# Attention of a vision transformer layer on pairs of images, with transposed scores

## What was changed

Phase one works on pairs of images, 12 steps a pair (six pairs of heads for each image). q and k are projected transposed (channels on partitions, the 396 tokens of a pair in the free dimension), and rotated and split in that layout. 24 DMAs a pair bring the high and low parts into the stacked layout that the scores read (three blocks of 16 a head). Scores are taken once with queries on partitions, for the maxima alone, and again, nine steps later, with keys on partitions; two more rows of the stacked operands carry the negated maxima (high and low part) and ones, and one exponential takes two heads out of PSUM. GpSimd zeroes the masked entries of the diagonal blocks. h goes to DRAM between embedding and residual and comes back. The bias of v is folded into that of the output projection; those of q and k are added on VectorE. The listing is cut to these parts.

```diff
-        parts = sb("parts", [128, 2, 2, H, 4, HD], F32R)
-        partsT = sb("partsT", [128, PAIRS, 2, T], F32R)
-        masked = sb("masked", [128, 3, T0 + T])
-        probs = sb("probs", [128, 4, T0 + T])
-        probsT = sb("probsT", [128, 6, T + T1])
+        qk = [sb(f"qk{c}", [128, 2, PAIRS, N2], F32R) for c in range(3)]
+        junk = sb("junk", [128, 2, T0 + T])
+        probsT = sb("probsT", [128, 4, 2, T + T1])
+        ps_s = [ctx.enter_context(nc.psum_tensor(f"ps_s{e}", [128, 512], F32)) for e in range(2)]
+        ps_t = ctx.enter_context(nc.psum_tensor("ps_t", [128, 2, 512], F32))
...
+            def m_rows(image):
+                m, (pair, a) = image_no(image), image
+                sp.wait_ge(s_m_lo, m + 1)
+                to = qk[buffer_of(pair)]
+                for e in range(2):
+                    for n, source in enumerate((m_high, m_low)):
+                        row = 64 * e + 3 * HD + n
+                        sp.dma_start(to[row:row + 1, 0, :, a * T:(a + 1) * T].bitcast(F32),
+                                     source[e:H:2, :].bitcast(F32)).then_inc(s_m[a], 16)
+            def qk_blocks(pair):
+                sp.wait_ge(s_lo, pair_no(pair) * 3 + 3)
+                after(sp, s_st, pair_no(pair) * 24 - 48)
+                to = qk[buffer_of(pair)]
+                for u in range(2):
+                    for e in range(2):
+                        for w, blocks in enumerate(((high, high, low), (high, low, high))):
+                            for b, source in enumerate(blocks):
+                                j, row = 4 * w + 2 * u + e, 64 * e + HD * b
+                                sp.dma_start(to[row:row + HD, w, u:PAIRS:2, :].bitcast(F32),
+                                             source[j:128:8, :, :].bitcast(F32))\
+                                    .then_inc(s_qk[buffer_of(pair)][u], 16)
+            def steps(pair):                                        # SyncE
+                for a in range(2):
+                    if image_live(image(pair, a, -1)):
+                        m_rows(image(pair, a, -1))
+                    if image_live(image(pair, a, 6)) and not first(image(pair, a, 6)):
+                        load_x(image(pair, a, 6))
+                    if image_live(image(pair, a, -3)):
+                        spill_h(image(pair, a, -3))
+                    if image_live(image(pair, a, -2)):
+                        load_h(image(pair, a, -2))
+                    if image_live(image(pair, a, 4)):
+                        store_h(image(pair, a, 4))
+                if pair_live(later(pair, 1)):
+                    qk_blocks(later(pair, 1))
...
+            def mask(image, p):                                     # GpSimd
...
+                for rows, first_col, width in ((T0, 0, T0), (T1, T, T1)):
+                    block_of = probsT[0:rows, at, :, first_col:first_col + width]
+                    op = pool.affine_select(block_of, block_of, [[0, 2], [1, width]], ALU.is_ge, zero, base=0,
+                                            channel_multiplier=-1)
+                op.then_inc(s_mask, 1)
...
+            def qk_project(pair, t):                                # TensorE
...
+                products = ((w_hi, 0, 0), (w_lo, 0, 0), (w_hi, 1, 1), (w_lo, 1, 1), (w_hi, 2, 2))
+                for e, (w, slab, k) in enumerate(products):
+                    mm = pe.matmul(ps_a[:, 0:N2], w[:, slab, of], zT[:, k, :],
+                                   start=(e == 0), stop=(e == len(products) - 1))
+            def scores(image, p):
...
+                if a == 0 and p < 2:
+                    pe.wait_ge(s_qk[c][p], (uses_before(pair) + 1) * 192)
+                after(pe, s_max, i * H + 2 * p)
...
+            def scores_T(image, p):
...
+                if p == 0:
+                    pe.wait_ge(s_m[a], pair_no(pair) * 64 + 64)
+                after(pe, s_exp, i * PAIRS + p)
+                col = a * T
+                for rows, at, to in ((T0, 0, slice(0, T)), (T1, T0, slice(T, T + T1))):
+                    for e in range(2):
+                        r = slice(64 * e, 64 * e + 3 * HD + 2)
+                        mm = pe.matmul(ps_t[0:rows, e, to], qk[c][r, 1, p, col + at:col + at + rows],
+                                       qk[c][r, 0, p, col + at:col + T], start=True, stop=True)
...
+            def exps(image, p):                                     # ScalarE
+                n = image_no(image) * PAIRS + p
+                act.wait_ge(s_st, n * 2 + 2)
+                after(act, s_pv, image_no(image) * G + p // 2 - 1)
+                act.activation(probsT[:, p_slot(image, p), :, :], ps_t[:, :, 0:T + T1], ACT.Exp, scale=SCALE)\
+                    .then_inc(s_exp, 1)
...
-            def probs_transpose(i, k):
-            def parts_transpose(m, p):
-            def probs_copy(i, k):
-            def parts_copy(m, p):
```

More of the change, by code:

```diff
@@ L37 @@
 P = T - NCLS
-LATE = 5
 EPS = 1e-5
@@ L81, in after, with over_pairs @@
     engine.wait_ge(sem, count)
[L84 to L91, removed]
+def over_pairs(engine, steps, begin=-3):
+    for r in range(begin, 2):
+        steps((0, r))
+    with engine.Fori(0, 9) as g:
+        for r in range(2, 5):
+            steps((g, r))
+    for r in range(29, 34):
+        steps((0, r))
 def phase_one(nc, ident, dram, spill, next_weights, s_w):
@@ L198, in phase_one @@
         s_wo = sem("s_wo")
+        s_res = [sem(f"s_res{a}") for a in range(2)]
         s_h1 = sem("s_h1")
-        s_spill = sem("s_spill")
+        s_spill = [sem(f"s_spill{a}") for a in range(2)]
+        patch, cls, h0 = spill
         early = [(embed, dram["embed_a"]), (embed_pos, dram["embed_b"])]
[L203 to L227, removed]
+        consts = [(w_raw, dram["wqkv"]), (ident, dram["ident"]), (bias, dram["bias_qk"]), (cos, dram["cos"]),
+                  (sin, dram["sin"]), (mask0, dram["mask0"]), (mask1, dram["mask1"]),
+                  (bias_v, dram["bias_v"]), (wo[0:HF], dram["wo"][0:HF]), (wo[HF:], dram["wo"][HF:])]
+        PRESETS = 3 + 3 * 4 + 9
         block = ctx.enter_context(nc.Block())
@@ new lines, in tile_rows, with store_h, load_h @@
+            def tile_rows(dst, m, t):
+                at, n = TILES[t]
+                return dst[bass.ds(m * T + at, n), :]
+            def store_h(image):
+                m, a, c = image_no(image), image[1], buffer_of(image[0])
+                sp.wait_ge(s_h0, m * 2 + 2)
+                for t, (at, n) in enumerate(TILES):
+                    sp.dma_start(tile_rows(h0, m, t), h[c][0:n, a, t, :]).then_inc(s_h0_out[c], 16)
+            def load_h(image):
+                m, a = image_no(image), image[1]
+                pair = image[0]
+                after(sp, s_spill[a], pair_no(pair) * 48)
+                if a == 0:
+                    sp.wait_ge(s_h0_out[buffer_of(pair)], (uses_before(pair) + 1) * 64)
+                for t, (at, n) in enumerate(TILES):
+                    sp.dma_start(hres[0:n, a, t, :], tile_rows(h0, m, t)).then_inc(s_res[a], 16)
@@ L258, in _ @@
                 sp.dma_start(to[:], dram[source]).then_inc(s_w, 16)
[L259 to L266, removed]
+            sp.wait_ge(s_preset, PRESETS)
+            over_pairs(sp, steps)
+            for a in range(2):
+                sp.wait_ge(s_spill[a], 48 * B // 2)
@@ L278, in _, with rstd_of @@
+            for c in range(3):
+                pool.memset(qk[c][:, 1, :, :].bitcast(F32), 1.0).then_inc(s_preset, 1)
+                pool.memset(v[c][:, :, :, :, 0:HD], 0.0).then_inc(s_preset, 1)
+                pool.memset(v[c][:, :, :, :, HD:HD + 1], 1.0).then_inc(s_preset, 1)
+                pool.memset(v[c][:, :, :, :, HD + 1:VC], 0.0).then_inc(s_preset, 1)
             pool.wait_ge(s_preset, PRESETS)
-            def rstd_of(m):
+            zero = pool.to_reg(0.0)
+            def rstd_of(image):
+                m, a = image_no(image), image[1]
@@ new lines, in steps @@
+            def steps(pair):
+                following = later(pair, 1)
+                for s in range(2 * PAIRS):
+                    a, p = divmod(s, PAIRS)
+                    if s in ROPE_SUM_AT and pair_live(following):
+                        rope_sum(following, ROPE_SUM_AT[s])
+                    i, k = softmax_at(pair, a, p)
+                    if image_live(i):
+                        mask(i, k)
+                    if s in ROPE_LOW_AT and pair_live(following):
+                        rope_low(following, ROPE_LOW_AT[s])
+                    if p == RSTD_AT and image_live(image(pair, a, 4)):
+                        rstd_of(image(pair, a, 4))
@@ L322, in _, with conv @@
+            over_pairs(pool, steps)
         @block.tensor
         def _(pe):
-            def conv(m, first, last):
-                for n in range(first, last):
+            def conv(image, first_product, last_product):
+                m, a = image_no(image), image[1]
+                for n in range(first_product, last_product):
```

(183 more changed lines are left out.)

613 lines of the change are left out of this document (252 added, 361 removed).

## What the kernel has to compute

```python
h = tok(x)                                    # [64, 198, 192]; convolution as a matmul over 768
n = layernorm(h)
q, k, v = (split_heads(n @ W.T + b) for W, b in ((Wq, bq), (Wk, bk), (Wv, bv)))
q, k = rope(q), rope(k)                       # x*cos + rot(x)*sin
scores = einsum('bhqd,bhkd->bhqk', q, k) / sqrt(16)
scores = where(causal, -inf, scores)
out = einsum('bhqk,bhkd->bhqd', softmax(scores), v)
h = h + merge_heads(out) @ Wo.T + bo
h = h + ffn(layernorm(h))                     # patch network and class experts
```

## Baseline

| | |
|---|---|
| median of 3 runs | 1850.5 us (1845.22 to 1857.99) |
| the profiled execution's own time | 1858.18 us, span 1856.4 us, mean granted clock 0.974 |
| busy share of the span | PE 94%, PEld 82%, DVE 72%, ACT 64%, POOL 41% |
| matmul instructions | 15478 |
| DMA | 78.76 MB, 53836 packets, mean 42 GB/s |
| L332 PE (convolution) | 1536 matmuls, 346.1 us |
| L411 PE (transpose of probabilities, first block) | 768, 234.1 us |
| L391 PE (transpose of the parts) | 1536, 200.2 us |
| L401 PE (scores) | 1536, 164.4 us |
| L604 DVE (copy of transposed probabilities) | 512, 220.3 us |
| L510 and L512 ACT (exponentials) | 768 each, 305.9 and 344.3 us |

### One profiled run, no edit

One profiled execution on the slowest core, in us unless ns is written; L12 is line 12 of the kernel. 1 busy time (PEld: TensorE's weight loads), 2 busy tenths in 40 slices (PEclk: granted clock), 3 DMA queues, 4 the chain that ended last, 5 costly groups with the idle time before them and its releaser, 6 DMA issues. The chain is left out here.

```text
span 1856.4 us, 55216 instructions
## 1 busy us (share of the span) xinstructions
PE 1741.5 (94%) x15478; PEld 1513.2 (82%) x15478; DVE 1328.0 (72%) x6769; ACT 1189.9 (64%) x3161; POOL 769.3 (41%) x978
## 2 busy tenths in 40 slices
PE   6999999999999999999999999999995999999978
PEld 5788888888888888888888888888874999999977
DVE  4777777777777777777777777777754888888861
ACT  2777777777777777777777777777762333333322
POOL 2443334433344333443334433344312566666640
PEclk8999999999999999999999999999966999999998
DMA  3111111111111111111111111111006111111110
GB/s 119 30 47 33 33 33 33 48 34 33 33 33 48 34 33 33 33 48 34 33 33 33 48 34 33 33 33 47 25 8 175 47 50 50 50 51 49 51 39 7
DMA packets 53836, 78.76 MB, mean 42 GB/s; under 512 B 5953, under 2 KB 44776, under 8 KB 53449
## 3 DMA queue, kind: packets, MB, share of 16 engines
q1 hardware_dynamic: 53802, 78.34, 14.1%
HBM read 58.86 MB, written 19.46 MB: 42 GB/s over the span
## 5 line engine op out<-in xcount | busy, mean ns | idle before, releaser
L510 ACT ACTIVATE probs<-masked,negmax 128x128 f32<-128x128 f32 x768 | 305.9, 398 | 140.0 <-DVE negmax L614 137.6
L612 DVE CUSTOM_DVE_ANT_0 masked<-ps,mask 128x128 f32<-128x128 f32 x768 | 217.7, 283 | 204.7 <-issue 204.7
L332 PE MATMUL ps<-conv_w,x 128*128 128x192 f32 (+1 forms) x1536 | 346.1, 343 | 10.8 <-DMA x<-in_x 10.8
L512 ACT ACTIVATE probs<-masked,negmax 70x198 f32<-70x198 f32 x768 | 344.3, 448 | 0.0
L297 POOL TENSOR_TENSOR parts<-rope,parts 128x384 fp32r<-128x384 f32 (+1 forms) x256 | 253.1, 1010 | 143.9 <-ACT parts L558 143.9
L304 POOL TENSOR_TENSOR v<-v_stage,zeros 128x128 f32<-128x128 f32 x192 | 95.6, 498 | 432.2 <-PE ps L432 431.7
L614 DVE CUSTOM_DVE_ANT_0 masked<-ps,mask 70x198 f32<-70x198 f32 x768 | 272.3, 355 | 0.0
L943 ACT ACTIVATE hidden<-f_ps,b 128x384 f32<-128x384 f32 x192 | 111.8, 582 | 235.9 <-PE f_ps L892 209.1
L549 ACT ACTIVATE partsT<-ps 128x396 fp32r<-128x396 f32 x384 | 189.6, 494 | 101.5 <-PE ps L391 101.3
L857 POOL TENSOR_TENSOR hidden_lo<-hidden,hidden_hi 128x384 fp32r<-128x384 f32 x192 | 199.3, 1056 | 133.5 <-DVE hidden_hi L995 133.5
L332 PEld LDWEIGHTS ps<-conv_w,x 128*128 128x128 f32 (+1 forms) x1536 | 220.8, 168 | 31.0 <-issue 7.0
(11 more groups left out here) (139 smaller groups left out, 3965.0 us busy)
## 6 DMA issues: line engine op xcount, KB each, us to landing
x<-in_x SPq DMA_DIRECT2D x64, 594.0 KB, 4.0
f_h<-h_patch SPq DMA_DIRECT2D x32, 288.0 KB, 2.9
out<-result SPq DMA_DIRECT2D x64, 96.0 KB, 1.7
h_patch<-h SPq DMA_DIRECT2D x64, 91.5 KB
a<-in_a SPq DMA_DIRECT2D x2, 2880.0 KB
h_patch<-h SPq DMA_DIRECT2D x64, 52.5 KB
out<-result SPq DMA_DIRECT2D x64, 48.0 KB, 1.9
w<-in_w SPq DMA_DIRECT2D x1, 1152.0 KB, 6.5
```

Of the source, the lines that this page charges most:

```text
L332: mm = pe.matmul(ps_c[0:rows, t * D:(t + 1) * D], x[:, c, at:at + rows], conv_w[:, c, :], start=(c == 0), stop=(c == KC - 1))
L510: act.activation(probs[0:T0, k % 4, 0:T0], masked[0:T0, k % 3, 0:T0], ACT.Exp, bias=negmax[0:T0, k, 0:1], scale=-1.0)
L512: act.activation(probs[0:T1, k % 4, T0:T0 + T], masked[0:T1, k % 3, T0:T0 + T], ACT.Exp, bias=negmax[0:T1, k, 1:2], scale=-1.0).then_inc(s ...
L612: dve.tensor_tensor_reduce(masked[0:T0, k % 3, 0:T0], bank[0:T0, 0:T0], mask0[:, :], -SCALE, 1e38, ALU.add, ALU.min, negmax[0:T0, k, 0:1])
```

## Forecast, written ahead of the run

TensorE was taken to bound phase one at 21.1 us an image; 4.0 us less work, with 4 us a pair of waiting, gives 19 us. Saving 134 us, less about 30 us for fill and drain: 1850 - 105 = 1745 us, range 1645 to 1850.

## Measured

Slower: a run takes 18.5% more time than it did.

The kernel takes 2197.23 us (median of 4 runs, 2183.73 to 2209.45) against 1854.24 us before (median of 4, one run more than in the table above): the ratio is 1.185, with a 95% interval of 1.176 to 1.195. It is slower by some 343 us.

The account below looks back on a forecast made before the run.

Parts of the forecast that it names:

- TensorE bounds the kernel before, and the change takes 4 us of work an image off it: Phase one: TensorE, busy 387.6 of 400 us, sets 21.1 us an image; net 4.0 us less gives 17.1 us.
- VectorE, ScalarE and GpSimd don't take over: Phase one: VectorE and ScalarE lose PSUM copies and half the exponential calls; GpSimd has room for the masks.
- The transfers and the single score banks cost 4 us a pair: Between pairs: 24 DMAs issued by SyncE take 8 to 12 us plus about 2 us to land; 4 us allowed.
- the slack: Some 10 us between issuing the blocks late in a pair, around step 9.5 of 12, and their use in the next.
- Full clock: Steady stretch of phase one: TensorE's work priced at full clock, about 34 us a pair.
- A longer fill and drain, 30 us: Ends of phase one: a pipeline in pairs fills and drains longer, taking about 30 us off the 134 us saved.
- The way to the other side that was named: Start of each pair: 24 DMAs take 20 us or more, 10 us wait, 44 us a pair, near 1930 us; slower 0.13.
- the gain hoped for: Phase one: 38 us a pair, 19 us an image, with 4 us of waiting included; 134 us less over 64 images.

## Afterwards

### Why the prediction was wrong

The forecast was 1745 us: 34 us of TensorE's work for a pair of images at full clock, and 4 us of waiting. The measured 2197 us come from 39.4 us of busy time and 13.3 us of idle time a pair.

The main cause of the loss is SyncE's one queue of DMA issues. The change sends 24 transfers a pair (of 16 partitions each) to build the stacked q and k, behind the transfers of x, of h and of the maxima; each issue takes some 0.64 us start to start, at 25 KB as at 74 KB, so the 24 take 16 us, and the last lands 2 us after that, when TensorE, in order, stands before the next pair's scores. SyncE has idle time, some 18 us a pair, but earlier in the pair, where it waits for the maxima; what hurts is that all 24 issues fall between the last low part of q and k and its use. With both waits for items of that queue taken away (scores for the maxima reading the blocks of the pair before, which had long landed, and the maxima's rows issued by ScalarE) the kernel took 1886.1 us instead of 2197.2 us, and a pair 42.5 us instead of 52.7 us; with the transposed scores one step later besides, so that no wait for a transfer was left, 1838.4 us and 40.9 us. Half of the 24 issues moved to ScalarE, same bytes, gave 2010.1 us. A third of the bytes by as many transfers gave 2195.4 us: it is the issues and not the bytes. Fewer transfers of the same bytes, or the blocks ahead of x and h in the queue, were not tried.

The Trainium skill says in "DMA: Bandwidth & Descriptors", Rules for kernel authors, that issuing from several engines adds no bandwidth and only saves the sequencer's issue time. Here that time was what TensorE waited for, and the 187 us gained with two engines agree with it, though the two together issued only a fifth faster than one (0.52 us against 0.64 us each) and the transfers landed later (4.4 us after the start of SyncE's issue instead of 2.7 us).

Point by point:

- **TensorE bounds the kernel before, and the change takes 4 us of work an image off it: borne out in the main.** Priced start to start, the new work came to 34 us a pair. With no wait for a transfer left, TensorE was busy 677.4 us of 800, with 19.6 pairs: 34.6 us a pair. That it fits so well is partly luck: part of it ran at half clock, and the four matmuls of a score, priced at 0.36 us as in the kernel before, took 0.26 us at full clock (0.24 us transposed).
- **VectorE, ScalarE and GpSimd don't take over: right.** They were busy 57%, 28% and 36% of the span. GpSimd's two masks took 0.40 and 0.30 us.
- **The transfers and the single score banks cost 4 us a pair: the step that failed.** It had the right place, and took an issue for a third to half a microsecond, so 8 to 12 us for 24, against 10 us of slack. Measured: 0.64 us and 16 us, a start 3.9 us late because x and h stood ahead in the queue, and 2 us to land, as estimated. TensorE waited 8.3 us a pair there; for the score banks it didn't wait. The issue was priced by one row of a transfer of another form, a store of h; and the slack was counted from the moment the data is ready, not from the moment the in-order queue comes to it.
- **The other idle time was not in the sum.** TensorE idled 13.3 us a pair; 5 us of it were short waits inside the steps (q and k's next projection for the rotation 1.5 us on average and up to 2.2 us, v's second projection for its copy 1.25 us, the values for the normalising 1.8 us). The forecast had 4 us for transfers and score banks together and nothing for these; with the transfers out of the way TensorE idled 6.3 us a pair.
- **Full clock was taken for granted.** The kernel before had a clock of 1.00 in its steady stretch with TensorE 97% busy; the changed one had 0.79 with 75%. The same work kept TensorE busy 39.4 us a pair at a mean clock of 0.78 and, with no transfer waited for, 34.6 us at 0.89: of the 11.8 us a pair between these two kernels 4.8 us are busy time and 7.0 us idle time. The clock alone is not the main cause: with the waits for the blocks filled by idle products it rose to 0.92, and the kernel still took 2171.0 us. What the 0.89 costs was not isolated.
- **A longer fill and drain, 30 us: overestimated.** Phase one less 32 pairs is 1752.1 - 32 x 52.7 = 66 us, against 1407.5 - 64 x 21.1 = 57 us before.

The drop to 1.2 GHz follows the gaps, and not only the long ones. With the blocks' wait taken away TensorE waited 8.5 us for the maxima's rows, and the ten microseconds behind that wait ran at 0.50 (first line). In one pair of the changed kernel the clock fell at 833.4 us (second and third line), ahead of the waits for the blocks: TensorE had stood still 0.57 us for the last of the maxima's rows and 1.25 us for v's copy between 830.0 and 832.2 us. (Columns: window, length, busy us and count of PE, PEld, DVE, ACT and POOL, granted clock, DMA share and GB/s.)

```profile
825.36:835.36 10.00, 9.76 (x55) 7.47 (x56) 4.08 (x25) 2.36 (x5) 3.56 (x10) 0.50 0.34 108
```

```profile
822.00:833.00 11.00, 9.18 (x88) 7.60 (x87) 7.67 (x48) 4.72 (x11) 5.40 (x13) 1.00 0.21 61
833.40:840.20 6.80, 6.80 (x47) 5.58 (x47) 3.24 (x26) 2.00 (x5) 2.47 (x8) 0.50 0.51 146
```

The Trainium skill, in "TensorE: Matmul & The Clock Gate", What's actually happening, says that the throttled clock is the default and activity releases it. The traces agree in direction: with idle products in the waits the clock was 0.92 instead of 0.79.

The way to the other side that was named, each pair waiting 10 us at its start for the 24 transfers, 44 us a pair and 1930 us, is what happened in kind: 16 us for the transfers, 8.3 us of waiting. Its time was too short because it left the shorter waits and the clock out: 52.7 us a pair. And the gain hoped for was smaller than forecast even without the queue: 40.9 us a pair against 42.2 us, where 38 us had been predicted with a wait included. What keeps it above 38 us are the short waits inside the steps and the clock; which of the two costs more stays open.

### What to carry to other kernels

Before replacing on-chip rearrangement by DMAs, count the issues and not the bytes: number of transfers times the start-to-start time measured on a transfer of the same form, plus everything that stands ahead in the same in-order queue, and hold that against the time between the last input's readiness and the first use; idle time of the queue elsewhere in the loop doesn't help. A wait that is removed at one reader of such a queue turns up at the next reader, so look at the queue itself before crediting the gain to a wait. When a matmul-bound kernel gets less work on its full engine but more dependences, price the remaining work with its gaps and at the clock that those gaps leave.

### What the runs showed of the hardware

- An SBUF-to-SBUF transfer of 16 partitions by 3 runs held SyncE 0.59 us (median) with runs of 1584 bytes and with runs of 528 bytes alike; a load of 594 KB to 128 partitions held it 0.39 us, the row transfers to one partition 0.67 to 0.71 us (medians). The time to issue went with the form and not with the size. With SyncE and ScalarE issuing such transfers at once, twelve on SyncE took 0.87 us each on average, single ones up to 1.8 us, and the median from issue to landing rose from 2.7 to 4.4 us; what they share was not tried.
- One exponential over two PSUM banks, 128 partitions x 536 elements, took 617 ns; the two that it replaces for each head took 398 and 448 ns.
- VectorE's product with the sines on 64 partitions x 396 elements took 629 ns, that with the cosines on 128 partitions 608 ns: half the partitions saved nothing.
